# Attention of a sandwich layer on 8 cores: q, k and v projected transposed, scores on tiles of 32 rows by 64 columns, loads from two queues, residual in one step

## The chip, the cores and the metric

The kernel runs on the 8 cores of one Trainium2 chip. No core talks to another: each owns 512 of the 4096 tokens and recomputes what it needs of its neighbours. A core has TensorE (PE; PEld is its weight load), VectorE (DVE), ScalarE (ACT), GpSimd (POOL) and SyncE (SP), which work from queues of their own and meet at semaphores. The metric is the device time of the slowest core, in microseconds.

## The reference

x is (2, 2048, 512), all in f32.

```python
x = x + layernorm(attention(layernorm(x)))
x = x + layernorm(ffn(layernorm(x)))

def attention(x):                 # 16 heads of 32, 4 kv heads, window 128, 16 meta keys
    q, k, v = x @ Wq + bq, *(x @ Wkv + bkv)
    q, k = rope(q), rope(k)       # pairs (2i, 2i+1) rotated by the position
    # a query sees itself and the 127 tokens before it, and tokens 0 to 15, causally
    return softmax(q @ k.T / sqrt(32)) @ v @ Wo + bo

def ffn(x):                       # 8 experts of width 128, the best 2 a token, and one shared
    w = top2(softmax(x @ gate_w.T))            # rescaled to sum 1
    return sum(w[e] * (gelu(x @ wd[e].T + bd[e]) @ wu[e].T + bu[e])) + shared(x)
```

## The kernel before

A core works on tiles of 128 tokens: four own ones, a halo (the 128 tokens ahead) and a set for the meta keys, the 16 tokens repeated eight times. Each set is normalised, turned by TensorE (x_transposes, L399), and split into a high part (rounded to the fast fp32r type) and a low part, the rest. A product is then three products, high by high, high by low and low by high (`terms`, L406). With x as the stationary operand, q, k and v come out with tokens on the partitions. Rope is done in three steps by VectorE and GpSimd (L1205, L971, L980, L983). For a score product at full precision q and k are each split and stacked four deep, 128 rows a head, and every head is turned by TensorE (`head_transposes`, L441). Scores (L468) are then one fp32r matmul a head:

```python
nc.tensor.matmul(s_bank[j][:, 0:KEYS], qT[:, h, :], kT[:, g, :], start=True, stop=True)
```

with KEYS = 272, the 16 meta keys and two tiles. VectorE adds the mask and takes the negated maximum (L1274), ScalarE the exponential with its row sum (L763); both read the score banks, s_bank0 to 3. The probabilities are turned (L476) into the three t banks, copied out by VectorE (L1260) and ScalarE (L728), and multiplied with v in four column tiles (L502); the meta keys go apart (L1013 gathers them, L483 turns, L510 multiplies). y is scaled by the inverse sums, which POOL widens (L1023) and TensorE turns (L490), split, and multiplied by Wo. Bias, layernorm and residual follow: VectorE normalises attn into attn_n (L1161), POOL or VectorE adds it to x (L1034, L1313), and a second layernorm gives the rows of the expert part (L526).

All order is written out by hand: each engine's queue is a list of calls, in a loop over tiles and, within, over the four groups of heads. TensorE does scores of group g, a projection of the next tile, heads of this one, and p transposes of the tile before. A table, TURNS, gives each use of a t bank its turn. The banks must be empty before the next use, the third after.

The experts' half starts with `down` (L617), first on the first 256 tokens of experts 0 to 5, between the last steps of attention, then on the last 256. The router's logits (L600) go to VectorE, which ranks the experts and writes weights to comb_rows (L1461 to L1498); these are turned (L627), copied to combT and spread over the partitions (L637). `up` (L644) and the last layernorm end the kernel.

All loads but one come from SP's queue, x of the first tile ahead, then the identity, the meta and halo rows, Wkv, Wq in halves, biases and tables. The expert weights wd and wu are asked for once the attention's raw weights and q are done with.

## Time and profile before

| | |
|---|---|
| time, median of 3 runs | 186.49 us (184.56 to 193.34) |
| profiled execution, span of the slowest core (5) | 182.9 us; the page gives no time of its own for it beside the span |
| spans of the 8 cores | 178.5 to 182.9 us |
| PE busy | 156.1 us (85%) |
| DVE busy | 134.5 us (74%) |
| ACT busy | 95.1 us (52%) |
| POOL busy | 82.9 us (45%) |
| moved by DMA | 12.46 MB |

Busy is the time in which an engine has an instruction under way. Matmuls are pipelined, so their single durations are longer than their spacing. The chain of waits, followed back from the last instruction, gives the spacing. An engine can be busy and still not set the end; which does is told by the chain and by what ended each idle time.

### The profile page before, as it was taken

To read this page: it belongs to the slowest core of one execution; us is meant where nothing else is said; L and a number is where in the kernel's file an instruction comes from. 1 tells how busy PE (TensorE), PEld (TensorE's weight loads), DVE (VectorE), ACT (ScalarE), POOL (GpSimd) and SP (SyncE) were. 2 spreads that over 40 slices of the span, in tenths; PEclk is the share of its full clock that TensorE was granted. 3 is DMA by queue.
4 is the path that set the end of the run, shared out by engine and by line. 5 is a ranking of instruction groups with operands and counts; after the bars stand their busy time and mean duration, and the time that the engine had idled before them with its cause. 6 is when DMAs were issued, how large, how long until landed. Compare 5 with 4: busy or idle time off the path is not lost.

```text
span 182.9 us, 2835 instructions; the slowest of 8 cores (178.5 to 182.9 us)
## 1 busy us (share of the span) xinstructions
PE 156.1 (85%) x928; PEld 126.0 (69%) x928; DVE 134.5 (74%) x348; ACT 95.1 (52%) x238; POOL 82.9 (45%) x105
## 2 busy tenths in 40 slices
PE   0278858979978999999999999999949999999950
PEld 0166837957876389848864857999939888887830
DVE  2658698889899978988799998875982330448673
...
DMA packets 5358, 12.46 MB, mean 68 GB/s; under 512 B 1120, under 2 KB 2144, under 8 KB 5088
## 3 DMA queue, kind: packets, MB, share of 16 engines
...
q0 software_dynamic: 144, 0.52, 1.0%
q8 instruction: 8, 0.13, 0.3%
...
HBM read 11.23 MB, written 1.05 MB: 67 GB/s over the span
## 4 chain that ended last, share of the span: by engine, by line
PE 55%; DVE 22%; DMA 7%; ACT 4%; POOL 4%; SPq 3%; issue 3%; POOLq 1%; ACTq 0%
PE t_bank L406 9%; PE t_bank L644 9%; DMA sin_sb<-sin 7%; PE s_bank L617 7%; PE t_bank L476 6%; PE t_bank L441 5%; DVE s_bank L1274 4%; PE t_bank L617 4%; ACT probs L763 3%; PE y_bank L644 2%; PE s_bank L468 2%; PE y_bank L502 2%; DVE rope_b L1205 2%; DVE pT L1260 2%; PE y_bank L406 2%
## 5 line engine op out<-in xcount | busy, mean ns | idle before, releaser
L763 ACT ACTIVATE probs<-s_bank,neg_max 128x272 f32<-128x272 f32 x64 | 30.4, 491 | 4.4 <-DVE neg_max L1274 4.3
L1274 DVE CUSTOM_DVE_ANT_0 s_bank<-s_bank,mask_sb 128x272 f32<-128x272 f32 x64 | 26.2, 470 | 1.4 <-PE s_bank L468 1.3
L1128 POOL TENSOR_TENSOR wu_lo<-wu_raw,wu_hi 128x512 fp32r<-128x512 f32 x6 | 7.7, 1290 | 27.1 <-ACT wu_hi L728 27.1
L476 PE MATMUL t_bank<-ident_sb,probs 128*128 128x128 f32 x128 | 17.9, 275 | 1.5 <-ACT probs L763 1.1
L468 PE MATMUL s_bank<-kT,qT 128*128 128x272 f32 x64 | 16.8, 349 | 1.9 <-ACT probs L763 1.1
L476 PEld LDWEIGHTS t_bank<-ident_sb,probs 128*128 128x128 f32 x128 | 14.2, 141 | 4.3 <-issue 2.4
L468 PEld LDWEIGHTS s_bank<-kT,qT 128*128 128x128 f32 x64 | 10.4, 196 | 5.8 <-ACT probs L763 4.0
L763 ACT ACTIVATION_READ_ACCUMULATOR probs<-s_bank,neg_max 128x1 f32 x64 | 13.3, 208 | 0.0
L728 ACT ACTIVATE pT<-t_bank 128x512 f32<-128x512 f32 x17 | 10.2, 604 | 4.8 <-PE t_bank L476 4.7
L1509 DVE TENSOR_TENSOR h_sb<-g_sb,s_bank 128x512 f32<-128x512 f32 x8 | 5.4, 684 | 9.6 <-PE s_bank L637 9.6
L617 PE MATMUL s_bank<-x2T_hi,wd_hi 128*128 128x256 f32 (+1 forms) x36 | 11.8, 327 | 0.0
L399 PE MATMUL t_bank<-ident_sb,xn 128*128 128x128 f32 x20 | 4.5, 364 | 8.3 <-DVE xn L1161 8.3
L617 PE MATMUL s_bank<-x2T_lo,wd_hi 128*128 128x256 f32 (+1 forms) x36 | 11.4, 317 | 0.0
L1260 DVE COPY pT<-t_bank 128x512 f32<-128x512 f32 x15 | 10.2, 683 | 1.6 <-PE t_bank L476 1.6
L617 PE MATMUL s_bank<-x2T_hi,wd_lo 128*128 128x256 f32 (+1 forms) x36 | 11.4, 317 | 0.0
L441 PE MATMUL t_bank<-ident_sb,q_stack 128*128 128x128 f32 x64 | 10.4, 301 | 0.4 <-POOL q_stack L1000 0.4
L644 PE MATMUL t_bank<-wu_hi,h_hi 128*128 128x512 f32 x27 | 10.7, 395 | 0.0
L644 PE MATMUL t_bank<-wu_hi,h_lo 128*128 128x512 f32 x27 | 10.6, 392 | 0.0
L644 PE MATMUL t_bank<-wu_lo,h_hi 128*128 128x512 f32 x27 | 10.6, 391 | 0.0
L1330 DVE TENSOR_TENSOR wd_lo<-raw,wd_hi 128x512 fp32r<-128x512 f32 x9 | 7.7, 874 | 3.6 <-ACT wd_hi L728 3.6
L1514 DVE TENSOR_TENSOR h_lo<-h_sb,h_hi 128x512 fp32r<-128x512 f32 x8 | 5.6, 711 | 6.0 <-ACT h_hi L728 5.9
L1000 POOL TENSOR_TENSOR q_stack<-rope_a,q_stack 128x512 f32<-128x512 f32 x6 | 8.8, 1482 | 2.3 <-ACT q_stack L728 2.3
...
## 6 DMA issues: line engine op xcount, KB each, us to landing
...
```

The lines of the kernel that those rows point to most:

```text
L406: last = nc.tensor.matmul(bank[:, 0:w.shape[2]], lhs[:, c, :], w[:, c, :], start=start and c == 0, stop=stop and c == KC - 1)
L441: last = nc.tensor.transpose(bank[:, j * P:(j + 1) * P], stack[:, first + j, :, :].rearrange("p s d -> p (s d)"), ident[:, :])
L468: nc.tensor.matmul(s_bank[j][:, 0:KEYS], qT[:, h, :], kT[:, g, :], start=True, stop=True).then_inc(s_full, 1)
L476: last = nc.tensor.transpose(bank[:, j * P:(j + 1) * P], keys, ident[:, :])
L617: last = nc.tensor.matmul(down_bank(e)[:, cols], w[:, e % DOWN_BUFS, c, :], x[:, c, cols], start=(i == 0), stop=(i == 3 * KC - 1))
L644: last = nc.tensor.matmul(u_bank[j][:, :], h[:, e % BUFS, tok], w[:, e % BUFS, :], start=(e == 0 and n == 0), stop=(e == UNITS - 1 and n = ...
L728: return nc.scalar.activation(out, in_, ACT.Copy)
L763: nc.scalar.activation(probs[:, h, :], s_bank[j][:, 0:KEYS], ACT.Exp, bias=neg_max[:, h:h + 1], scale=-1.0, accum_out=row_sum[:, h:h + 1]) ...
L1000: nc.gpsimd.tensor_tensor(lo, rows, hi, ALU.subtract).then_inc(qk_lo_ready, 1)
L1128: nc.gpsimd.tensor_tensor(wu_lo[:, e % BUFS, :], wu_raw[:, e, :], wu_hi[:, e % BUFS, :].bitcast(F32), ALU.subtract).then_inc(wu_lo_ready, 1)
L1260: nc.vector.tensor_copy(pT[:, g, s, :], psum_of(use)[:, :]).then_inc(emptied[use[0]], 1)
L1274: nc.vector.tensor_tensor_reduce(out=s_bank[j][:, 0:KEYS], in0=s_bank[j][:, 0:KEYS], in1=mask_sb[:, t, :], scale=-SCALE, scalar=3e38, op0= ...
```

## The change

The projections take the weights as the stationary operand and the turned x as the moving one, so that q, k and v come out transposed, with head and dimension on the partitions. The tokens lie in one row of 688 columns: halo, meta, then blocks of 64 with the 16 meta tokens repeated in between, so that each block of 64 queries finds its 208 keys (16 meta and three blocks) side by side. The weights are laid out by the host: part r of q holds head r of each kv group. Rope runs over the columns; the neighbour in a pair is fetched by a shuffle of partitions, in the PSUM bank on VectorE for the first keys and queries, otherwise by ScalarE (copy with bias), VectorE (shuffle) and POOL (three products and sums).

Scores are plain f32 matmuls with 32 rows (one head's dimension) and 64 columns (a block of queries), placed with tile_position at one of 4 x 2 places of the array; a bank holds one kv group. A chunk is 128 queries by four heads, one of each group; there are 16. The keys of a chunk are turned in two pieces, 128 and 80. The meta keys need no steps of their own. v is turned once a block. Values are 16 matmuls of 256 columns a tile.

The first loads are dealt to two queues: ACT's brings the identity and the first k and q weights. ACT normalises five of the six input sets. The residual takes attn times its inverse deviation plus x in one step, and leaves the mean's share (shift_attn) to be added by ScalarE (shift_x) in the experts' half. The router ranks two tiles at a time, the first two between the layernorms of the last tiles, and the comb rows are turned after all the half products. The bias rows of `up` are split in fewer steps.

```diff
+META_AT = [128, 336, 544]
+META_STRIDE = META_AT[1] - META_AT[0]
+BLOCK_AT = [144, 208, 272, 352, 416, 480, 560, 624]
+WIDTH = 688
+WIDE = META_AT[0] + len(META_AT) * META_STRIDE
+WINDOW = META + 3 * HALF
+REST = WINDOW - P
+WINDOW_AT = [0, 64, 128, 208, 272, 336, 416, 480]
...
+            sp.dma_start(x_all[:, 0, :], ins["x_rows"][0]).then_inc(ld_halo, 16)
+            sp.dma_start(x_all[:, 1, :], ins["x_rows"][1]).then_inc(ld_x0, 16)
+            sp.dma_start(x_meta[:, :], ins["x_meta"]).then_inc(ld_meta, 16)
+            sp.dma_start(x_all[:, 2, :], ins["x_rows"][2]).then_inc(ld_x1, 16)
+            sp.dma_start(w_raw[:, Q_PART + 1, :, :], ins["w_q"][:, 1]).then_inc(ld_w[Q_PART + 1], 16)
+            sp.dma_start(b_col[:, :, :], ins["b_col"]).then_inc(ld_bcol, 16)
+            sp.dma_start(cs[0][:, :, K_COLS[0]], ins["cs0"][:, :, K_COLS[0]]).then_inc(ld_cs0[0], 16)
...
+            def projection(use, m, cols, newest):
+                bank, n = take(*use), cols.stop - cols.start
+                pe.wait_ge(xTh_ready, newest + 1)
+                pe.wait_ge(w_hi_ready, m + 1)
                 for c in range(KC):
...
+                    nc.tensor.matmul(bank[:, 0:n], w_hi[:, m, c, :], xT_hi[:, c, cols], start=(c == 0), stop=False)
+                wait_emptied(pe, ("xT", newest))
+                for c in range(KC):
+                    nc.tensor.matmul(bank[:, 0:n], w_hi[:, m, c, :], xT_lo[:, c, cols], start=False, stop=False)
+                pe.wait_ge(w_lo_ready[m], 1)
+                for c in range(KC):
+                    last = nc.tensor.matmul(bank[:, 0:n], w_lo[:, m, c, :], xT_hi[:, c, cols], start=False, stop=(c == KC - 1))
+                last.then_inc(t_full, 1)
...
+                    pe.wait_ge(q_first, t + 1)
+                for g in range(KV):
+                    if c and g % 2 == 0:
+                        pe.wait_ge(exp_done, (c - 1) * KV + g + 2)
+                    head = slice(g * HD, (g + 1) * HD)
+                    for h in range(2):
+                        b = 2 * t + h
+                        at = BLOCK_AT[b] - Q_GROUPS[group].start
+                        last = nc.tensor.matmul(s_bank[g][h * HALF:(h + 1) * HALF, 0:WINDOW], qT[head, r, group, at:at + HALF],
+                                                kT[head, WINDOW_AT[b]:WINDOW_AT[b] + WINDOW], start=True, stop=True,
+                                                tile_position=(g * HD, h * HALF))
+                    last.then_inc(s_full, 1)
...
-                if g == 0:
-                    wait_emptied(pe, ("kT", t + FIRST_SET if t else HALO_SET))
-                for j in range(REP):
-                    h = g * REP + j
-                    if t or g:
-                        pe.wait_ge(exp_done, t * HEADS + h - REP + 1)
-                    nc.tensor.matmul(s_bank[j][:, 0:KEYS], qT[:, h, :], kT[:, g, :], start=True, stop=True).then_inc(s_full, 1)
...
-            def values(t, s):
...
-                v_tile = t + 1 if s == own_slot(t) else t
-                for g in range(KV):
-                    nc.tensor.matmul(y_bank[HD * g:HD * (g + 1), :], v_sb[:, v_tile, g * HD:(g + 1) * HD], pT[:, g, s, :],
-                                     start=(s == 0), stop=False, tile_position=(0, HD * g), skip_group_check=True)
...
+                y_rows = y_bank[:, :].rearrange("p (r q) -> p r q", r=REP)
+                for h in range(2):
+                    b = 2 * t + h
+                    for s, (v, pT, keys_in) in enumerate(((v_main, pT_main, P), (v_rest, pT_rest, REST))):
+                        for g in range(KV):
+                            head, at = slice(g * HD, (g + 1) * HD), g * P + h * HALF
+                            last = nc.tensor.matmul(y_rows[head, :, h * HALF:(h + 1) * HALF], v[0:keys_in, b, head], pT[0:keys_in, :, at:at + HALF],
+                                                    start=(s == 0), stop=(s == 1), tile_position=(0, g * HD), skip_group_check=True)
+                            if h and s:
+                                last.then_inc(y_full, 1)
...
-            scores(0, 0)
-            query_heads(0, 3)
-            kv_product(FIRST_SET + 1)
-            x_transposes(FIRST_SET + 2)
...
+            for c in SLOTS:
+                scores(c)
+                if c % REP == 1 and c > REP:
+                    inverse_transposes(c // REP - 1)
+                    values(c // REP - 1)
+                if c:
+                    p_transposes(c - 1)
+                if c == 0:
+                    keys(1)
+                if c < 2:
+                    queries(c + 2)
+                if c == 2:
+                    value_rows(0)
+                if c == 3:
+                    value_transposes(0)
+                if c == 4:
+                    x_transposes(4)
+                    x_transposes(5)
+                if c == 5:
+                    keys(2)
+                if c in (6, 7, 8, 9):
+                    queries(c - 2)
+                if c == 10:
+                    x2_transposes(0)
+                if c in (6, 12, 15):
+                    out_product(c // 5 - 1)
+                if c == 8:
+                    value_rows(1)
+                if c == 9:
+                    value_transposes(1)
 
...
-                if e == SPLIT_DOWN - 2:
-                    combine_turn()
                 down(e, last_tiles)
+            combine_turn()
...
+            def normalise_in(n):
+                if n in SET_OF[2:]:
+                    wait_full(act, ("xT", SET_OF[SET_OF.index(n) - 2]))
+                rows = rows_of(n)
+                act.wait_ge(shifted_in, SHIFTED.index(n) + 1)
+                nc.scalar.activation(xn_rows(n), x_rows(n), ACT.Identity, bias=shift_in[0:rows, n:n + 1], scale=rs_in_sb[0:rows, n:n + 1]).then_inc(xn_ready[n], 1)
...
+            act.dma_start(ident[:, :], ins["ident"]).then_inc(ld_eye, 16)
+            act.dma_start(w_raw[:, K_PART, :, :], ins["w_kv"][:, K_PART]).then_inc(ld_w[K_PART], 16)
+            act.dma_start(w_raw[:, Q_PART, :, :], ins["w_q"][:, 0]).then_inc(ld_w[Q_PART], 16)
...
+            def shift_x(j):
+                act.wait_ge(attn_shift, j + 1)
+                act.wait_ge(xn2_ready, j + 1)
+                nc.scalar.activation(x_own[:, j, :], x_own[:, j, :], ACT.Identity, bias=shift_attn[:, j:j + 1], scale=1.0).then_inc(shifted_x[j], 1)
 
...
+            def rope(out, rows, swap, cos, sin, swapped, n, roped):
+                steps.mark(nc.gpsimd.tensor_tensor(out, rows, cos, ALU.mult))
+                pool.wait_ge(swapped, n)
+                steps.mark(nc.gpsimd.tensor_tensor(swap, swap, sin, ALU.mult))
+                steps.wait()
+                nc.gpsimd.tensor_tensor(out, out, swap, ALU.add).then_inc(roped, 1)
...
+            def rope_in_bank(use, m, out, cols, roped, at=0):
...
+                steps.mark(nc.vector.scalar_tensor_tensor(out, x, b_col[:, 0, m:m + 1], table[:, 0, :], ALU.add, ALU.mult))
+                steps.wait()
+                steps.mark(nc.vector.stream_shuffle(x, x, SWAP))
+                steps.wait()
+                steps.mark(nc.vector.scalar_tensor_tensor(x, x, b_col[:, 1, m:m + 1], table[:, 1, :], ALU.add, ALU.mult))
+                steps.wait()
+                nc.vector.tensor_tensor(out, x, out, ALU.add).then_inc(roped, 1)
...
-            def attn_out(t):
-                if t >= 2:
-                    wait_full(dve, ("x2T", t - 2))
-                normalise(attn_n[:, t % 2, :], attn[:, t % 2, :], "attn", rs_attn, t + 1, attn_n_ready)
-            def last_residual():
-                t = TILES - 1
-                dve.wait_ge(attn_n_ready, t + 1)
-                nc.vector.tensor_tensor(x_own[:, t, :], attn_n[:, t % 2, :], x_own[:, t, :], ALU.add).then_inc(x1_ready, 1)
+            def residual(t):
+                _, mv, _, rs = stats["attn"]
+                dve.wait_ge(rs_attn, t + 1)
+                nc.vector.scalar_tensor_tensor(x_own[:, t, :], attn[:, t % 2, :], rs[:, 0:1], x_own[:, t, :], ALU.mult, ALU.add).then_inc(x1_ready, 1)
+                nc.vector.tensor_scalar(shift_attn[:, t:t + 1], mv[:, 0:1], rs[:, 0:1], -1.0, ALU.mult, ALU.mult).then_inc(attn_shift, 1)
 
             def variance_x1(t):
                 dve.wait_ge(x1_ready, t + 1)
...
+            router_logits(0)
             out_bias(last)
             variance_attn(last)
+            down_low(4)
             x2_low(last - 1)
-            attn_out(last)
-            last_residual()
+            residual(last)
             variance_x1(last)
+            down_low(5)
             xn2_out(last)
+            router_ranks(0)
             x2_low(last)
             up_low(0, wu_lo_ready)
```

In the loop over the groups TensorE's queue was this in the kernel before, for half a tile (s_bank holds scores, q_stack is q in parts, t_bank takes what is turned or projected):

```order
L468 MATMUL s_bank<-kT,qT 128x272 x4
L406 MATMUL t_bank<-w_hi,xT_hi 128x512 x4
L406 MATMUL t_bank<-w_lo,xT_hi 128x512 x4
L406 MATMUL t_bank<-w_hi,xT_lo 128x512 x4
L441 MATMUL t_bank<-ident_sb,q_stack 128x128 x4
L476 MATMUL t_bank<-ident_sb,probs 128x128 x8
L468 MATMUL s_bank<-kT,qT 128x272 x4
L406 MATMUL t_bank<-w_hi,xT_hi 128x256 x4
L406 MATMUL t_bank<-w_hi,xT_lo 128x256 x4
L406 MATMUL t_bank<-w_lo,xT_hi 128x256 x4
L441 MATMUL t_bank<-ident_sb,q_stack 128x128 x4
L476 MATMUL t_bank<-ident_sb,probs 128x128 x8
```

In the changed kernel chunks 7 and 8 stand at that place:

```order
L418 MATMUL s_bank<-kT,qT 64x208 x8
L427 MATMUL t_bank<-ident_sb,probs 128x128 x4
L431 MATMUL t_bank<-ident_sb,probs 80x128 x4
L369 MATMUL t_bank<-xT_hi,w_hi 128x272 x4
L372 MATMUL t_bank<-xT_lo,w_hi 128x272 x4
L375 MATMUL t_bank<-xT_hi,w_lo 128x272 x4
L418 MATMUL s_bank<-kT,qT 64x208 x8
L427 MATMUL t_bank<-ident_sb,probs 128x128 x4
L431 MATMUL t_bank<-ident_sb,probs 80x128 x4
L369 MATMUL t_bank<-xT_hi,w_hi 128x272 x4
L372 MATMUL t_bank<-xT_lo,w_hi 128x272 x4
L375 MATMUL t_bank<-xT_hi,w_lo 128x272 x4
```

The head transposes (q_stack) are gone, scores are eight small matmuls in place of four, and a chunk has two lots of p transposes (128 and 80 keys) and one projection of 272 columns.

At the start VectorE had this between the low part of the halo and the first maxima:

```order
L1181 TENSOR_TENSOR xT_lo<-t_bank,xT_hi 128x512
L1197 TENSOR_TENSOR probs<-s_bank,b_qkv 128x128
L1199 TENSOR_TENSOR v_sb<-s_bank,b_qkv 128x128
L1205 TENSOR_TENSOR probs<-probs,sin_sb 128x64 x2
L1238 TENSOR_TENSOR probs<-probs 128x16x32
L1243 TENSOR_TENSOR q_stack<-rope_a,q_stack 128x8x64 x2
L1188 TENSOR_TENSOR qk<-y_bank,b_qkv 128x512
L1248 CAST qT<-t_bank 128x512
L1205 TENSOR_TENSOR rope_b<-qk,sin_sb 128x256 x2
L1161 TENSOR_SCALAR xn<-x_own,mv_in,rs_in 128x512
L1274 ISA s_bank,neg_max<-s_bank,mask_sb 128x272
```

In the changed kernel it is this, from the low parts of x to the first maxima:

```order
L1026 TENSOR_TENSOR xT_lo<-t_bank,xT_hi 128x4x128 x2
L1026 TENSOR_TENSOR xT_lo<-t_bank,xT_hi 128x4x3x16
L1026 TENSOR_TENSOR xT_lo<-s_bank,xT_hi 128x4x2x64
L1036 SCALAR_TENSOR_TENSOR kT<-s_bank,b_col_sb,cs_sb 128x272
L1038 STREAM_SHUFFLE s_bank<-s_bank 128x272
L1040 SCALAR_TENSOR_TENSOR s_bank<-s_bank,b_col_sb,cs_sb 128x272
L1042 TENSOR_TENSOR kT<-s_bank,kT 128x272
L1036 SCALAR_TENSOR_TENSOR qT<-y_bank,b_col_sb,cs_sb 128x128
L1038 STREAM_SHUFFLE y_bank<-y_bank 128x128
L1040 SCALAR_TENSOR_TENSOR y_bank<-y_bank,b_col_sb,cs_sb 128x128
L1042 TENSOR_TENSOR qT<-y_bank,qT 128x128
L1057 STREAM_SHUFFLE q_swap<-q_rows 128x272
L1076 ISA s_bank,neg_max<-s_bank,mask_sb 128x208
```

The splits and stacks are gone. Rope of the first keys and queries (SCALAR_TENSOR_TENSOR, STREAM_SHUFFLE) is done in the bank, and the shuffle for the second queries stands before the first maxima.

On TensorE, the turning of the router's rows stood between two lots of half products:

```order
L617 MATMUL t_bank<-x2T_hi,wd_lo 128x256
L617 MATMUL t_bank<-x2T_lo,wd_hi 128x256
L627 MATMUL s_bank<-ident_sb,comb_rows 32x128 x4
L617 MATMUL t_bank<-x2T_hi,wd_hi 128x256
L617 MATMUL t_bank<-x2T_hi,wd_lo 128x256
L617 MATMUL t_bank<-x2T_lo,wd_hi 128x256
```

Now it stands behind the last of them:

```order
L542 MATMUL t_bank<-x2T_hi,wd_hi 128x256
L542 MATMUL t_bank<-x2T_hi,wd_lo 128x256
L542 MATMUL t_bank<-x2T_lo,wd_hi 128x256
L551 MATMUL s_bank<-ident_sb,comb_rows 64x128 x4
L559 MATMUL s_bank<-combT,pick_sb 128x512
L542 MATMUL s_bank<-x2T_hi,wd_hi 128x512
L542 MATMUL s_bank<-x2T_hi,wd_lo 128x512
```

The matmuls of two experts' halves (24) are now ahead of the turn, and spread follows at once.

## Rows read from the trace of the kernel before

**Rows 1.** Busy time by stretch: us, each engine with its instructions, granted clock, DMA share, GB/s.

```profile
0.00:33.80 33.80, 20.03 (x100) 17.00 (x101) 23.22 (x49) 10.19 (x16) 15.51 (x22) 0.95 0.63 169
33.80:111.00 77.20, 73.36 (x474) 54.49 (x473) 69.20 (x212) 59.49 (x181) 43.43 (x62) 0.98 0.17 62
125.30:143.30 18.00, 15.43 (x105) 14.29 (x104) 12.07 (x32) 8.98 (x15) 6.22 (x5) 0.91 0.10 29
143.30:171.60 28.30, 28.30 (x124) 22.89 (x123) 12.58 (x18) 10.73 (x18) 7.74 (x6) 1.00 0.00 1
```

**Rows 2.** The chain that ended last, 66 to 83 us: start us, us, what.

```profile
66.16 2.78 PE t_bank L406 x12
...
70.45 0.50 PE s_bank L468 x4
70.95 1.43 PE t_bank L406 x12
...
72.82 0.87 PE t_bank L476 x8
...
79.43 1.85 PE y_bank L502 x16
81.28 1.05 PE y_bank L510 x2
```

**Rows 3.** Timeline of the start: start us, us, engine, line, instruction, [idle before <-releaser].

```profile
3.47 0.69 DVE L1152 BATCH_NORM_STATS2 st_in<-x_own 128x6 f32<-128x512 f32 x1 [3.47 <-DMA x_own<-x]
...
11.48 1.22 PE L406 MATMUL s_bank<-w_hi,xT_hi 128*128 128x256 f32 x4 [0.98 <-ACT xT_hi L728]
...
12.50 1.05 PE L406 MATMUL s_bank<-w_hi,xT_lo 128*128 128x256 f32 x4
...
20.70 0.69 DVE L1181 TENSOR_TENSOR yT_lo<-t_bank,yT_hi 128x512 fp32r<-128x512 f32 x1 [1.58 <-DMA sin_sb<-sin]
...
27.73 1.19 PE L406 MATMUL y_bank<-w_hi,xT_lo 128*128 128x512 f32 x4 [2.55 <-DVE xT_lo L1181]
...
29.39 1.93 PE L441 MATMUL t_bank<-ident_sb,probs 128*128 128x128 f32 x8 [0.47 <-DVE probs L1238]
...
33.80 0.74 PE L468 MATMUL s_bank<-kT,qT 128*128 128x272 f32 x4
```

**Rows 4.** Timeline of TensorE, 107 to 109 us.

```profile
107.52 0.60 PE L483 MATMUL t_bank<-ident_sb,meta_probs 128*64 128x128 f32 x4
108.05 1.50 PE L502 MATMUL y_bank<-pT,v_sb 128*32 128x512 f32 x12
```

**Rows 5.** Timeline of VectorE and ScalarE at 34 us, then two groups of instructions.

```profile
34.69 0.48 DVE L1274 CUSTOM_DVE_ANT_0 s_bank<-s_bank,mask_sb 128x272 f32<-128x272 f32 x1
...
35.09 0.48 DVE L1274 CUSTOM_DVE_ANT_0 s_bank<-s_bank,mask_sb 128x272 f32<-128x272 f32 x1
...
35.35 0.48 ACT L763 ACTIVATE probs<-s_bank,neg_max 128x272 f32<-128x272 f32 x1
...
35.81 0.49 ACT L763 ACTIVATE probs<-s_bank,neg_max 128x272 f32<-128x272 f32 x1
...
L1260 DVE COPY pT<-t_bank 128x512 f32<-128x512 f32 x15 | 10.2, 683 | 1.6 <-PE t_bank L476 1.6
...
L1000 POOL TENSOR_TENSOR k_stack<-rope_a,k_stack 128x256 f32<-128x256 f32 x3 | 2.2, 739 | 0.7 <-ACT k_stack L728 0.7
```

**Rows 6.** The router: the turn's group with its idle time, then the chain.

```profile
L627 PE MATMUL s_bank<-ident_sb,comb_rows 128*32 128x128 f32 x4 | 1.0, 414 | 2.6 <-DVE comb_rows L1498 2.6
...
120.47 1.41 PE t_bank L617 x12
...
135.43 1.03 PE s_bank L627 x4
136.46 3.89 PE t_bank L617 x24
```

1457 lines of the change are left out of this document (627 added, 830 removed).

## The prediction, made before the changed kernel had run

> **What bounds the kernel now.** I read first the busy time by stretch, then the chain that ended last in order of time, then the timeline where the chain changes hands. By stretch [rows 1] the program has four parts. Up to 33.8 us, where the first scores start, TensorE is busy for 20.0 us of 33.8. From there to 111.0 us (attention, up to the first product of the experts) it is busy for 73.4 of 77.2 us, VectorE for 69.2, ScalarE for 59.5: TensorE sets the pace and two others are close behind. From 125.3 to 143.3 us (the router) TensorE is busy for 15.4 of 18.0 us at a granted clock of 0.91. From 143.3 us on it is full, and the change leaves that work alone.
>
> The chain gives TensorE's prices at the full clock [rows 2]: q product 2.78 us for 12 x 512 columns (0.45 ns a column), k/v product 1.43 for 12 x 256, four scores of 272 columns 0.50, eight 128x128 transposes 0.87, values 1.85 for 16 records of 32 columns' width, meta values 1.05. The start is no chain of matmuls. The first q projection waits for w_lo and tables, rope goes by three engines, and q and k are split and turned before a score can run [rows 3].
>
> **The start.** Today: x is there at 3.47; the k/v matmuls from 11.48 run at the lower clock, 1.2 GHz (four 256-column ones from 11.48 to 12.50, 0.25 each, where 1.43/12 = 0.12 is the full one, 2.4 GHz); tables at 20.7; heads turned from 29.39 to 33.8; scores at 33.80 [rows 3]. In the change the chain is: halo statistics 3.5 to 4.6; the second tile's to 5.7; ScalarE normalises both by 8; xT_high of four sets, two w_high and the third normalise (0.6 to 0.8 each) run one after the other on ScalarE to 12.9, with the fourth transposes at 11.1 to 12.2 (their times are those of today's rows for the same shapes). Then keys(0), 12 x 272 columns, at the lower clock (0.25 each): 12.2 to 15.2. queries(0) to 18.2 at worst, its rope in the bank (four VectorE steps of 0.3 to 0.4) to 19.9. **Scores at 20**, against 33.8: 13.8 us sooner. No heads are turned and no halves made on the way. Best end 17.5 (clock up sooner), worst 27 (a late load or shared VectorE time).
> Loads: until then the change needs 1.9 MB by its tile sizes, where the tables of today come last of 3.2 MB, at 20.7 [rows 3]; at the same rate that is about 12 us, ahead of the use. The Trainium skill (Trainium Kernel Development and Optimization, Key Constraints) says that loads issued from several engines share the same DMA engines and save issue time alone. By that the second queue is worth three issues; the sum above takes nothing from it.
>
> **The loop, TensorE.** 16 chunks (a tile's 128 queries by 4 heads, one of each kv group) replace 16 groups.
> - Scores: 8 matmuls of 32 rows x 64 columns, 208 moving columns, plain f32, per chunk. Unknown. The nearest row is that of the values: 16 records in 1.85 us, four side by side in column tiles, so about 0.46 us for a round of four at 512 columns, or 0.9 for both records [rows 2]. One score matmul alone would be 0.9 x 208/512 = 0.37. All eight together 0.4 a chunk, four together 0.75, one after the other 3.0. I take 0.9: two rounds and the seams. It costs 14.4 where today has 8.0 (64 x 0.125).
> - Seams: between transposes and column tiles the trace has about 0.1 us (107.52 + 0.44 to 108.05) [rows 4]. The skill (TensorEngine Tiling (Array Packing), Key Properties) says that a change of tiling mode drains TensorE, and this change has some 40 such switches in place of 8. The row puts them at 4 us in all, which the 0.9 holds. By that rule they could be dearer; 16 us at 0.4 more each is rival 4.
> - p transposes 15 x 0.87 = 13.1. Projections in the loop (15 groups' worth: k 144 + 272, v 416 + 272, six q of 272 columns, 12 matmuls each) 15.2. Value transposes 1.8, x and x2 transposes 1.3, inverses 1.3. Values 3 x 1.9 (16 of 256 columns in four rounds). Out products 3 x 2.8 = 8.4. Sum with the scores: **61 us**. Gone are 88 head transposes (9.7 us), 16 meta ones (1.8), and about 1 us a tile of values.
>
> **The loop, VectorE.** A maximum is repeated each 0.40 us today; from 272 to 208 columns, at 0.85 ns a column (683 at 512, 480 at 272), 0.35 [rows 5]: 64 x 0.35 = 22.4. Copies of pT_rest 15 x 0.68 = 10.2. Rope in the bank 3.2, swaps 3.2, statistics 6 x 1.1, the rest 11.7 (copies, low parts, out_bias, residual, y). Sum **57**. The swap is a shuffle that no row shows: bounds 0.28 (the 512-column copy less 480 columns) and 0.68 (that copy itself). I take 0.4, from its 272 columns.
> **ScalarE**: exponentials 64 x 0.43 = 27.5 (0.46 apart today at 272 columns [rows 5]), pT_main 9, the rest 17: **54**. It gets the normalising and the widened inverses. **POOL**: 8 ropes of three 272-column steps at 0.75 to 0.8 (0.739 at 256 [rows 5]), 19 us. They are hidden, except before chunks 1 to 3, where swap, sine and sum (2 us) lie between a projection and its scores.
>
> Three engines now have 54 to 61 us of work, in 16 chunks coupled by the s banks. So the sum is made chunk by chunk, taking the longest. TensorE's is 1.77 + its extras, VectorE's 2.0 + extras. From chunk 0 to 15: 5.6 (rope on VectorE before the second maxima), 3.5, 4.1, 2.9, 2.8, 5.6, 6.1, 4.1, 5.8, 6.5, 3.0, 2.9, 4.6, 4.5, 3.9, 4.6, in all 70.5. Scores of groups 2 and 3 wait for the last exponential of the chunk before with everything behind them on TensorE; I add 2.5 for that. **73 us**: the loop ends at 93. Then x2, p and inverse transposes, the copy that the values wait for, and the values: 4.3. The first expert product starts at 97.3, today at 110.95 [rows 1]: **13.7 sooner**. Weights for it are asked for in chunk 10 (about 68 us) and land some 10 us later, in time. The residual step spares one VectorE or POOL step a tile, hidden in the loop and, in the last tile, under the five first halves: nothing.
>
> **The router.** TensorE waits 2.6 us for comb_rows and then runs 24 matmuls in 3.89 us, where 12 take 1.41 elsewhere [rows 6]: stall 2.6, half clock 1.1, 0.5 for the turn. The change ranks two tiles while VectorE waits for x2T and turns the rows after all twelve half products. VectorE's rows get ready about as long after the last x2T as now, the half products end there too, and the combT copy (0.6) and its seam now stand bare, about 1 us. Gain **3.5** (0 to 5). shift_x adds four ScalarE steps of 0.6 in a stretch where it is busy for 10.7 of 28.3 us [rows 1]: nothing; if it were late, the sum to the output would be late by as much.
>
> **Sum.** 182.9 (span) - 13.7 - 3.5 = 165.7. The three runs shown have a median of 186.49, 3.6 above the profiled span, and I add that: **169 us**. A measurement here can tell 2%: under 182.8 is faster, over 190.2 slower.
>
> **Rivals.**
> 1. Row tiles do not overlap: a chunk's scores take 3.0, 34 us more on TensorE. About 28 of it is exposed (chunks 10 and 11 have room). 169 + 28 = 197, slower. It turns at 0.9 + 21/16 = 2.2 us a chunk. Against it: column tiles overlap [rows 2]. For it: no row shows row tiles, and here neighbours share a bank. 0.08.
> 2. The clock. After 2.55 us of idling the eight head transposes from 29.39 took 1.93 and not 0.87, and the router's stall did the same [rows 2, 3, 6]. The loop would leave TensorE idle for some 12 of 73 us, mostly in gaps under 1 us. If a fifth of the loop ran at half clock, 6 to 9 us: 177. The skill (TensorE: Matmul & The Clock Gate, The HAM clock gate) calls the low clock the default that activity lifts, and these rows agree. 0.13.
> 3. The start gains half: ScalarE's chain and the POOL ropes make it 26 to 27. 176. 0.12.
> 4. The coupling is worse than 2.5 us: three t banks take four or five uses a chunk, in-order queues add 1 us a chunk, or each seam costs 0.5 and not 0.1. 185, no change. 0.09.
> 5. It overlaps better: scores 0.5, start at 18, stalls hidden. 160. 0.13.
> The forecast keeps 0.45, its own range 163 to 174.
>
> **Numbers.** Faster: the forecast, 2, 3 and 5, nearly all: 0.82. Within 2%: rival 4 and the tails of 2 and 3: 0.10. Slower: 0.08. The range 157 to 184 leaves out rival 1, half of rival 4 and the far end of rival 5.
>
> **What would show it.** First scores near 20 us (17.5 to 27). Score records of a chunk within 0.9 us of each other. 4.6 us a chunk, with no engine over 90% in the loop. Granted clock at 0.95 or more there. The first expert product near 97 and no 2.6 us gap before the comb turn. Wrong would be: scores that start one after the other, POOL ropes as the releaser of the first chunks beyond 2 us each, or a start past 27.

## The result: 170.7 us, faster by 8%, and the profile after

The changed kernel takes 170.74 us (median of four runs, 170.02 to 171.11) against 185.98 for the kernel before, run beside it (184.56 to 193.34); the ratio is 0.921, with a 95% interval of 0.915 to 0.927. The forecast was 169. The profiled execution has a span of 169.1 us and took 170.88. In some executions one or more cores hold a lower granted clock for a while and the time comes out longer; ratios are taken from executions that are not slow in this way as a whole, though one or two such cores can be in them, and where too few were left there is no ratio.

The page of the changed kernel: busy time and share of the span by engine, the slices of the granted clock, two DMA queues, and the chain by line.

```profile
PE 140.3 (83%) x1124; PEld 113.6 (67%) x1124; DVE 108.7 (64%) x352; ACT 91.2 (54%) x240; POOL 60.3 (36%) x70
...
PEclk9999999998799999999999999999999999999998
...
q1 hardware_dynamic: 4160, 10.92, 21.2%
q10 hardware_dynamic: 432, 0.59, 2.0%
...
PE t_bank L566 9%; PE s_bank L542 9%; DMA x_all<-x_rows 6%; ACT probs L690 6%; POOL w_lo L882 4%; PE y_bank L457 3%; PE s_bank L418 3%; PE t_bank L542 3%; PE y_bank L566 2%; PE t_bank L427 2%; PE t_bank L369 2%; PE t_bank L375 2%; PE t_bank L372 2%; PE t_bank L431 2%; PE t_bank L467 2%
```

In the chain the first entry after the products is a load of x, and the third a weight's low half on POOL: both belong to the start. Busy time by stretch of the same core 5, columns as in [rows 1]: the start, its first chunks, the rest of the loop, the two stretches around the router, the full experts' part, the end.

```profile
0.00:22.80 22.80, 10.42 (x57) 9.51 (x58) 10.32 (x30) 8.28 (x13) 7.49 (x13) 1.00 0.86 215
22.80:31.00 8.20, 6.76 (x76) 5.72 (x76) 7.35 (x34) 5.66 (x21) 6.93 (x8) 1.00 0.21 73
31.00:99.20 68.20, 61.47 (x641) 44.93 (x641) 49.14 (x185) 48.96 (x159) 26.22 (x31) 0.97 0.22 71
99.20:115.40 16.20, 15.28 (x116) 14.38 (x116) 14.10 (x39) 4.92 (x10) 5.33 (x7) 1.00 0.08 20
115.40:129.60 14.20, 13.49 (x98) 12.69 (x99) 9.19 (x31) 7.87 (x14) 1.80 (x2) 1.00 0.11 35
129.60:157.80 28.20, 28.20 (x124) 22.85 (x124) 11.52 (x18) 13.19 (x22) 8.31 (x6) 1.00 0.00 1
```

By the events that end each part (the stretches above are rounded to a tenth or two), core 5 in both:

| part | before | predicted | after |
|---|---|---|---|
| start, to the first scores | 33.8 | 20.0 | 22.8 |
| loop, to the first expert product | 77.2 | 77.3 | 76.3 |
| first expert product to first up product | 32.2 | 28.7 | 30.3 |
| from there to the end | 39.7 | 39.7 | 39.7 |
| span | 182.9 | 165.7 | 169.1 |
| median of the runs over that span | 3.6 (of 186.49) | 3.6 | 1.6 |

So 13.8 us went, 11 of them ahead of the first scores. The loop, though wholly rewritten, takes the same time within 1 us. Over the eight cores the first scores lie between 20.7 and 22.8 us (30.7 to 33.8 before), the loop takes 76.1 to 77.0 and the third part 30.3 on every core.

**Scores.** Timeline of TensorE at one chunk; 16 records are eight matmuls.

```profile
50.20 0.61 PE L418 MATMUL s_bank<-kT,qT 32*64 32x208 f32 x16
50.73 0.65 PE L427 MATMUL t_bank<-ident_sb,probs 128*128 128x128 f32 x4
51.23 0.60 PE L431 MATMUL t_bank<-ident_sb,probs 128*80 128x128 f32 x4
```

The next instruction starts 0.54 us after the first record. The first records of all eight start within 0.05 us of one another, and the second ones, 0.23 us later, likewise; a record lasts 0.37 us on average. So the eight places overlap, across heads and across the two halves of a bank.

**The start.** Timelines of VectorE (two of the statistics, each released by a load of x) and of POOL.

```profile
4.25 0.69 DVE L993 BATCH_NORM_STATS2 st_in<-x_all 128x6 f32<-128x512 f32 x1 [4.25 <-DMA x_all<-x_rows]
...
7.73 0.69 DVE L993 BATCH_NORM_STATS2 st_in<-x_all 128x6 f32<-128x512 f32 x1 [2.39 <-DMA x_all<-x_rows]
```

```profile
17.34 3.76 POOL L882 TENSOR_TENSOR w_lo<-w_raw,w_hi 128x512 fp32r<-128x512 f32 x3 [2.26 <-ACT w_hi L639]
23.91 1.28 POOL L882 TENSOR_TENSOR w_lo<-w_raw,w_hi 128x512 fp32r<-128x512 f32 x1 [2.82 <-ACT w_hi L639]
25.15 0.77 POOL L890 TENSOR_TENSOR qT<-q_rows,cs_sb 128x272 f32<-128x272 f32 x1
...
26.72 0.75 POOL L894 TENSOR_TENSOR qT<-qT,q_swap 128x272 f32<-128x272 f32 x1
27.43 1.27 POOL L882 TENSOR_TENSOR w_lo<-w_raw,w_hi 128x512 fp32r<-128x512 f32 x1
```

The chain at the start goes back to one load, asked for at 2.1 us and landing at 12.1, and the next piece of it is that load's statistics.

```profile
2.12 9.98 DMA x_all<-x_rows
...
12.12 0.70 DVE st_in L993
...
14.99 1.13 PE s_bank L360 x4
```

The fourth transposes start at 15.0, where I had 11.1. On POOL there is an idle time of 2.82 us before 23.91, put down to a high half of a weight. That weight was not late. L881 waits for a count of m + 1, the number of the part, while ScalarE makes the value part (number 1) last and after `empty_queries(1)`. So the low half of the last query weight waits for a weight that it does not use.

### The profile page after: what moved, and what is told of

Read it like the earlier page. It is cut to its first block, busy times and chain, and to the rows that moved or that the text cites. A ratio compares the mean times of both kernels' runs of the same rounds, so it can differ in the third digit from the quotient of the medians.

```text
span 169.1 us, 3157 instructions; the slowest of 8 cores (166.8 to 169.1 us)
## 1 busy us (share of the span) xinstructions
PE 140.3 (83%) x1124; PEld 113.6 (67%) x1124; DVE 108.7 (64%) x352; ACT 91.2 (54%) x240; POOL 60.3 (36%) x70
## 4 chain that ended last, share of the span: by engine, by line
PE 53%; ACT 13%; DVE 10%; POOL 10%; DMA 6%; issue 5%; SPq 1%; POOLq 1%; ACTq 0%; DVEq 0%
PE t_bank L566 9%; PE s_bank L542 9%; DMA x_all<-x_rows 6%; ACT probs L690 6%; POOL w_lo L882 4%; PE y_bank L457 3%; PE s_bank L418 3%; PE t_bank L542 3%; PE y_bank L566 2%; PE t_bank L427 2%; PE t_bank L369 2%; PE t_bank L375 2%; PE t_bank L372 2%; PE t_bank L431 2%; PE t_bank L467 2%
## 5 line engine op out<-in xcount | busy, mean ns | idle before, releaser
L690 ACT ACTIVATE probs<-s_bank,neg_max 128x208 f32<-128x208 f32 x64 | 27.4, 439 | 15.7 <-DVE neg_max L1076 13.2
L1076 DVE CUSTOM_DVE_ANT_0 s_bank<-s_bank,mask_sb 128x208 f32<-128x208 f32 x64 | 22.1, 404 | 2.9 <-PE s_bank L418 2.8
L418 PE MATMUL s_bank<-kT,qT 32*64 32x208 f32 x256 | 13.0, 370 | 5.1 <-ACT probs L690 2.8
L1067 DVE COPY pT_rest<-t_bank 80x512 f32<-80x512 f32 x16 | 10.9, 680 | 5.4 <-PE t_bank L431 5.3
L431 PE MATMUL t_bank<-ident_sb,probs 128*80 128x128 f32 x64 | 10.1, 283 | 1.7 <-ACT v_main L639 1.7
L639 ACT ACTIVATE pT_main<-t_bank 128x512 f32<-128x512 f32 x16 | 9.6, 599 | 1.9 <-PE t_bank L427 1.9
L427 PE MATMUL t_bank<-ident_sb,probs 128*128 128x128 f32 x64 | 10.4, 286 | 0.0
L427 PEld LDWEIGHTS t_bank<-ident_sb,probs 128*128 128x128 f32 x64 | 6.8, 141 | 4.9 <-issue 4.9
L882 POOL TENSOR_TENSOR w_lo<-w_raw,w_hi 128x512 fp32r<-128x512 f32 x6 | 7.6, 1278 | 5.1 <-ACT w_hi L639 5.1
L1129 DVE TENSOR_TENSOR wd_lo<-wd_raw,wd_hi 128x512 fp32r<-128x512 f32 x9 | 6.5, 733 | 4.1 <-ACT wd_hi L639 4.0
## 6 DMA issues: line engine op xcount, KB each, us to landing
x_all<-x_rows SPq DMA_DIRECT2D x1, 512.0 KB, 10.4
```

The lines of the kernel that those rows point to most:

```text
L418: last = nc.tensor.matmul(s_bank[g][h * HALF:(h + 1) * HALF, 0:WINDOW], qT[head, r, group, at:at + HALF], kT[head, WINDOW_AT[b]:WINDOW_AT[ ...
L427: last = nc.tensor.transpose(bank[:, g * P:(g + 1) * P], probs[:, c % 2, g, 0:P], ident[:, :])
L431: last = nc.tensor.transpose(bank[0:REST, g * P:(g + 1) * P], probs[:, c % 2, g, P:WINDOW], ident[:, :])
L639: return nc.scalar.activation(out, in_, ACT.Copy)
L690: nc.scalar.activation(probs[:, c % 2, g, :], s_bank[g][:, 0:WINDOW], ACT.Exp, bias=neg_max[:, c % 2, g:g + 1], scale=-1.0, accum_out=row_ ...
L882: nc.gpsimd.tensor_tensor(w_lo[:, m, :, :], w_raw[:, m, :, :], w_hi[:, m, :, :].bitcast(F32), ALU.subtract).then_inc(w_lo_ready[m], 1)
```

## The experiments

Twelve kernels ran, four at a time on one chip each: e1 to e4, e5 to e8, e9 to e12. Ratios are to the kernel before, run beside them on the same chip.

### The start: a false wait and the order of the loads

e1 replaces `w_hi_ready, m + 1` on TensorE and POOL by `w_hi_ready, W_TURN[m]`, the turn in which ScalarE makes the part. 

> The waits for the high parts of the weights count by the part's number, while ScalarE makes the value part last; so the low part of the fourth query part waits for the value part, which is behind a copy of queries. Here each wait counts by the true turn; nothing else changes. Theory A (POOL's chain sets chunks 1 to 3): POOL's 2.8 us of waiting before 23.9 us goes, the scores of chunk 1 start 2 to 2.8 us sooner (25 in place of 27.5) and the time falls by 1.5 to 2.5 us, ratio to the changed kernel about 0.99. Theory B (the loop is bound later by TensorE and ScalarE and takes it up): chunk 1 sooner, time the same within 0.5 us.

Measured: the second chunk starts 3.6 us after the first (4.8 before the edit), but chunk 6 27.2 us after it (27.4). On six cores the loop takes 76.1 to 76.2 us, against 76.1 to 76.4 on the six cores of the changed kernel with a like clock. The stall is gone and its time is not: the interval from the third to the fourth chunk grows from 3.8 to 4.7 us. Where the clock holds the false wait costs at most 0.2 us, as Theory B has it. The two other cores took 80.0 us at a low clock (below). This was no exception: in five of the six executions of e1 some cores took over 3 us more than the fastest, and the median is 173.68 us, so there is no ratio, and the mended wait is not shown to help the kernel as a whole.

e2 asks for the rows of x first in both queues, e3 puts all early loads on SyncE's queue in order of use:

```
-            act.dma_start(ident...)      # e3: these three
-            act.dma_start(w_raw[K_PART]) #     go to sp, in turn
-            act.dma_start(w_raw[Q_PART])
```

> Both queues load x rows first: halo, meta and the second tile on SyncE's, the first tile and the identity on ScalarE's, weights behind them. Theory A (the two queues share the DMA engines, and weights not needed yet delay the x rows to 7.7 and 12.1 us): first tile lands by 5, second by 8, first scores at about 20 in place of 22.8, time 2 to 3 us less. Theory B (the start is bound by ScalarE's chain and not by loads): first scores within 1 us of 22.8, time the same.

> The loads of the ScalarE queue are put into SyncE's, in the order halo, first tile, identity, meta, second tile, k weights, two q weights. Theory A (a second queue adds no bandwidth): x rows land sooner than with two queues (first tile by 5.5, second by 8), k weights later (10 to 11), first scores at 21 to 23, time within 1.5 us of the changed kernel, rather below it. Theory B (the second queue is what made the start short): first scores at 25 or later, time 2 us or more above.

Measured: e2 168.55 us, ratio 0.911 (0.906 to 0.916); e3 169.46, ratio 0.913 (0.907 to 0.919). First scores over the cores: 18.8 to 20.4 in e2, 18.6 to 20.0 in e3, 20.7 to 22.8 in the changed kernel. The last statistics of the start begin at 8.0 to 8.5 in e3 and at 10.4 to 12.1 in the changed kernel. The first tile's statistics begin at 4.3 to 4.8 in e3 and at 7.1 to 8.4 in the changed kernel. In e3, core 5:

```profile
4.36 0.68 DVE L993 BATCH_NORM_STATS2 st_in<-x_all 128x6 f32<-128x512 f32 x1
...
8.39 0.67 DVE L993 BATCH_NORM_STATS2 st_in<-x_all 128x6 f32<-128x512 f32 x1
```

So the second queue did not shorten the start; it held up x by 2 to 3 us, since identity and weights were moved beside it. Theory A holds in both in the main; e3's start comes sooner than its 21 to 23. Since e2 still has two queues and its ratio is the same, it is the order that matters, not the number of queues. In e3 the forecast's 20 us is reached.

### The loop: who sets its pace

e4 issues each score matmul twice. 

> Every score matmul is issued twice in a row on the same place of the array. The second of a pair can't run beside the first. A chunk's scores take 0.54 us now for 16 records. If the eight places overlap, doubling adds 0.4 to 0.6 us a chunk on TensorE, 6 to 9 us in all; if they ran one after the other it could not be 0.54 to begin with. Theory A (TensorE sets the pace of most chunks): time 5 to 8 us more. Theory B (ScalarE's and VectorE's chain sets it): under 3 us more.

Measured: 173.79 us, ratio 0.940 (0.935 to 0.945). A chunk's 32 records take 0.95 to 1.02 us. The added 0.42 x 16 = 6.7 us of TensorE work lengthen the loop from 76.4 to 79.7 us on all eight cores, by half. By the ratios the time is some 3.5 us above the changed kernel's, between the two theories.

e5 is the changed kernel again, beside e6, e7 and e8. 

> The changed kernel unaltered, as the yardstick for the three runs beside it. Theory: the same ratio to the kernel before as first measured, 0.921, about 170.5 us, first scores near 22.8 us and the first expert product near 99.2. Rival: the ratio moves by over 1% from chip to chip, in which case the small differences of the runs beside it can only be read against this run.

Measured: 170.46 us, ratio 0.921 (0.917 to 0.926). Loop 76.2 to 76.8.

```
 e6: in0=s_bank[g][:, WINDOW // 2:WINDOW], in1=mask_sb[:, c // REP, WINDOW // 2:WINDOW]
 e7: activation(probs[:, c % 2, g, WINDOW // 2:WINDOW], s_bank[g][:, WINDOW // 2:WINDOW], ...)
```

> The masked maxima look at the right 104 of the 208 columns of each window only, so each of the 64 VectorE steps should fall from a pace of 0.33 us to about 0.22 (the other half is left unmasked, and the output is not the reference's). That takes some 7 us of VectorE's 49 in the loop. Theory A (no engine binds the loop alone; the round scores, maxima, exponentials, transposes binds as a chain, and four maxima stand in it one behind the other): the last maximum of a chunk is about 0.45 us earlier, and half to all of it is seen per chunk: 3 to 6 us less in all. Theory B (my chunk sums: VectorE longest in only a few chunks, TensorE in the others): under 2.5 us. Theory C (TensorE alone binds): nothing, within 0.7 us.

> The exponentials read and write the right 104 of the 208 columns only (the left half of the probabilities is zero throughout, set once before the first load, and the output is not the reference's). Each of the 64 ScalarE steps should fall from a pace of 0.41 us to 0.30 to 0.33, about 6 us of ScalarE's 49 in the loop. Theory A (the chain of a chunk binds): 2 to 5 us less, as for the maxima, since the next scores wait for the exponentials. Theory B (chunk sums, ScalarE never the longest): under 1.5 us. If both short versions gain about half of what they take away, the loop is bound by the round and not by an engine.

Groups of the two operations at full length (changed kernel, core 5, 31.0 to 99.2 us), then shortened (core 1, the loop): busy us, mean ns, idle time.

```profile
L690 ACT ACTIVATE probs<-s_bank,neg_max 128x208 f32<-128x208 f32 x56 | 24.0, 440 | 13.6 <-DVE neg_max L1076 11.2 <-PE t_bank L438 2.4
L1076 DVE CUSTOM_DVE_ANT_0 s_bank<-s_bank,mask_sb 128x208 f32<-128x208 f32 x56 | 19.3, 403 | 2.9 <-PE s_bank L418 2.8
```

```profile
L1076 DVE CUSTOM_DVE_ANT_0 s_bank<-s_bank,mask_sb 128x104 f32<-128x104 f32 x52 | 12.3, 294 | 4.7 <-PE s_bank L418 4.7
```

```profile
L690 ACT ACTIVATE probs<-s_bank,neg_max 128x104 f32<-128x104 f32 x56 | 19.0, 350 | 14.6 <-DVE neg_max L1077 12.0 <-PE t_bank L438 2.5
```

Measured: the maxima's pace falls from 0.33 to 0.22 us, 7 us in all; the loop becomes 75.4 to 76.4 us on seven cores, 0.7 to 0.9 less than at a like clock, and the ratio is 0.922 (0.916 to 0.929), no difference: the eighth core had a low clock, took 78.1 us and was the slowest. The exponentials' pace falls from 0.41 to 0.32, some 6 us in all; the loop takes 74.2 to 75.6, typically 1.8 less, and the ratio is 0.910 (0.906 to 0.915), 2 us less. For each microsecond of work added, the loop takes 0.5 more on TensorE; for each taken away it gives back 0.3 on ScalarE and 0.1 on VectorE. No engine binds alone. That TensorE binds in about half the time and ScalarE in a third is a reading of these shares, not shown chunk by chunk. For the maxima Theory B holds (under 2.5 us; Theory C's 0.7 is just passed). For the exponentials the gain just reaches the 2 us of Theory A, but as a third of what was taken away: one round that binds as a whole would have given back half or more in both.

### The residual in one step

e8 goes back to two:

```
+ VectorE: attn = (attn - mean) * rs
+ POOL (VectorE in the last tile): x_own = attn + x_own
- VectorE: x_own = attn * rs + x_own;  shift_attn = -mean * rs
- ScalarE: shift_x(j)
```

> The residual as before the change: VectorE normalises the attention rows, POOL adds them to x (VectorE does so for the last tile), and ScalarE's later shifting step is gone; all else as in the changed kernel. Theory A (the prediction's term, nothing): within 0.7 us of the changed kernel. Theory B (the one-step form spares the POOL step of 1.67 us between normalising and the statistics of x1, which stands in the chain of the third tile, close to the experts' start): 0.5 to 2 us slower. Theory C (the one-step form takes 1.23 us in the loop against 0.55 for normalising alone, and ScalarE's four shifts fall away): up to 1 us faster.

Measured: 175.46 us, ratio 0.945 (0.939 to 0.952): 4 to 5 us slower than the changed kernel. On the three cores that keep their clock the loop takes 78.5 to 78.6 us and the router part 30.8, 2.1 and 0.5 more than in the changed kernel, so 2.6 us are the step's own. VectorE of e8, core 1, and below it the same place in e5, core 1:

```profile
60.40 0.87 DVE L1112 TENSOR_SCALAR attn<-attn,mv_attn,rs_attn 128x512 f32<-128x512 f32 x1
62.68 0.69 DVE L996 BATCH_NORM_STATS2 st_x<-x_all 128x6 f32<-128x512 f32 x1 [1.41 <-POOL x_all L880]
63.41 0.18 DVE L998 BATCH_NORM_AGGREGATE mv_x<-st_x 128x2 f32<-128x6 f32 x1
63.62 0.15 DVE L1000 TENSOR_SCALAR ve_x<-mv_x 128x1 f32<-128x1 f32 x1
63.70 0.68 DVE L1070 COPY pT_rest<-t_bank 80x512 f32<-80x512 f32 x1
```

```profile
60.55 1.12 DVE L1109 SCALAR_TENSOR_TENSOR x_all<-attn,rs_attn,x_all 128x512 f32<-128x512 f32 x1
...
61.72 0.68 DVE L993 BATCH_NORM_STATS2 st_x<-x_all 128x6 f32<-128x512 f32 x1
```

TensorE's waits in e8, core 1, 62 to 71 us: line waited for, us in total, times, longest.

```profile
PE t_bank L438 <- DVE pT_rest L1070: 1.2, 1, 1.2
```

The statistics wait 1.41 us for POOL's sum. Behind them in VectorE's queue stands the copy of a t bank, and TensorE wants that bank for the inverses: 1.2 us idle. The second tile's step does the same at 92 us, before the out product (0.9 us). In the changed kernel neither wait is there, and the two intervals are 1.1 us shorter each. Theory B had the sign, but not the size (0.5 to 2 us), and only the 0.5 us in the router part can be its chain of the last tiles; 2.1 us come, in the first and second tile, of what was queued behind.

### The clock

The other 2 us of e8 are the clock. Five of its cores show it; core 5, by stretches (columns as in [rows 1]; the clock is the third number from the right):

```profile
70.00:74.00 4.00, 2.74 (x41) 1.75 (x39) 3.35 (x15) 3.19 (x12) 3.23 (x4) 1.00 0.03 7
74.00:78.00 4.00, 4.00 (x34) 2.23 (x35) 3.44 (x16) 3.14 (x13) 0.14 (x1) 0.63 1.04 359
78.00:82.00 4.00, 4.00 (x15) 3.33 (x14) 1.24 (x6) 2.37 (x9) 0.00 (x0) 0.52 0.97 327
82.00:86.00 4.00, 4.00 (x55) 2.42 (x57) 2.53 (x10) 1.39 (x5) 0.00 (x0) 1.00 1.04 336
```

Between 70 and 75.9 us stand two chunks with nothing beside scores and transposes (10 and 11, counted from 0); TensorE is busy for 2.74 of 4 us and is then held at about 1.2 GHz for some 7 us, the out product among them. The same place cost cores 2 and 5 of e1 2.4 us; a second fall, at 91 to 95 us, cost them 1.4 more (loop 80.0). The experts' weights load at the same time at full share, so there were two suspects. e12 is e8 with `p_transposes(c - 1, 2 if c in (10, 11, 12, 13) else 1)`. 

> The kernel with the residual in two steps, and the transposes of the probabilities issued twice at four chunks (10 to 13), same inputs, same outputs: about 0.9 us of added TensorE work a chunk in the stretch where it is busy for only 2.7 of 4 us. With the two steps five of eight cores showed a granted clock of 0.5 to 0.6 from 74 to 82 us. Theory A (the low clock follows from the light stretch ahead of it): no core shows it, the loop takes 78.5 to 80 us on all cores, and the time is 0 to 2 us below that of the two-step kernel (175.5) in spite of the added work. Theory B (the low clock has another cause): some cores still show it and the time is 1 to 3 us above.

Core 0 of e12, whose chunks lie nearest in time to those of the rows above:

```profile
70.00:74.00 4.00, 3.58 (x48) 2.58 (x36) 3.56 (x16) 3.18 (x12) 2.91 (x4) 1.00 0.23 48
74.00:78.00 4.00, 3.87 (x44) 2.98 (x41) 3.29 (x15) 3.03 (x13) 0.00 (x0) 1.00 0.91 373
78.00:82.00 4.00, 4.00 (x31) 3.21 (x36) 0.93 (x4) 2.07 (x8) 0.00 (x0) 1.00 1.00 340
```

Later in the same core:

```profile
88.00:92.00 4.00, 2.64 (x28) 1.73 (x28) 2.62 (x11) 2.78 (x10) 2.54 (x2) 0.93 0.01 5
92.00:96.00 4.00, 3.93 (x15) 3.01 (x14) 3.74 (x14) 2.09 (x9) 0.55 (x1) 0.64 0.00 0
```

Measured: from 73 to 83 us all eight cores show 1.00, under the same DMA share, so the load alone does not bring the low clock. But all eight fall later, between 91 and 101 us, for 4 us or, on two of them, 7 to 8, behind chunks that were not filled and leave TensorE as light (2.64 of 4 us on core 0); in e8 two cores fell there. The loop takes 81.1 to 83.5 us on the eight cores. The time is 177.34 us, ratio 0.959 (0.955 to 0.963), 2.5 us above e8 by the ratios. So Theory A is right of the place that was filled, as far as eight cores of one profile can tell, and wrong of the loop and the time, which came out as Theory B had them: the filling moved the fall and did not remove it. A light stretch doesn't bring the low clock each time: the changed kernel has the same 2.7 us of 4 and no core fell at 70 to 83 us in either of its two profiles, though by the cores' times (172.0 us at a mean clock of 0.955) one did in one of its ten executions.

The fall also goes with the mended wait. Where e1's edit is in the kernel (e1, e10, e11), 18 of 20 executions have cores that took over 3 us more than the fastest; in the changed kernel, e2 and e3, without it, 4 of 18. No run separates the edit from the chip and from chance, so the cause stays open.

A second place, at 38 to 46 us, falls on all cores of the changed kernel. Its core 5:

```profile
38.00:40.00 2.00, 1.53 (x22) 0.83 (x20) 1.80 (x8) 2.00 (x5) 0.00 (x0) 1.00 0.03 8
40.00:42.00 2.00, 0.80 (x4) 0.73 (x5) 0.36 (x3) 2.00 (x7) 1.26 (x1) 0.79 0.00 0
42.00:44.00 2.00, 2.00 (x18) 1.67 (x21) 0.69 (x1) 2.00 (x7) 1.09 (x1) 0.50 0.00 0
```

ScalarE is full there (2.00 of 2.00): two high halves of Wo of 1 us, widened inverses and value copies meet in chunks 3 to 5. TensorE waits 1.67 us for v_main and goes on at half clock. On three cores of e1 and of e2, and on all of e4, the clock holds here. A fall of some 4 us costs next to nothing: the loop takes 76.1 us on those cores of e1 and e2 and 76.1 to 76.4 on the others. One of some 8 us costs about 0.8.

### The router

e9 turns the rows ahead of the last two half products, and ranks the first two tiles after the last `x2_low`. 

> The router's order as before the change: the rows are turned between the half products, ahead of the last two, and the first two tiles are ranked after the last low half of x and two low weights. The rest is the changed kernel. Theory A (the prediction's term): TensorE waits again for the rows with no work it may take, some 2 to 2.6 us, with part of the work behind it at the lower clock; 2 to 4 us longer from the first expert product to the first up product (30.3 us in the changed kernel, 32.4 before). Theory B (much of the gain was another stretch's): under 1.5 us.

```profile
122.83 0.63 PE L551 MATMUL s_bank<-ident_sb,comb_rows 128*64 128x128 f32 x4 [2.23 <-DVE comb_rows L1179]
```

Measured: 172.6 us, ratio 0.932 (0.929 to 0.936), 2 us more than e5's ratio. The stall is 2.2 us on all cores; the line is core 3's. From the first expert product to the first up product five cores take 31.6 us and three 33.1; these three run the products behind the stall at half clock. Against 30.3 in the changed kernel the order is worth 1.3 us where the clock holds (Theory B) and 2.8 where it falls (Theory A). Core 2 is one of the three:

```profile
118.00:122.00 4.00, 2.06 (x18) 1.86 (x16) 3.53 (x21) 2.53 (x4) 0.00 (x0) 1.00 0.01 2
122.00:126.00 4.00, 3.70 (x19) 3.71 (x20) 1.50 (x4) 3.27 (x7) 0.00 (x0) 0.59 0.02 4
```

In the changed kernel the turn is followed by a bare copy, as foreseen:

```profile
125.06 0.60 PE L551 MATMUL s_bank<-ident_sb,comb_rows 128*64 128x128 f32 x4
126.34 0.50 PE L559 MATMUL s_bank<-combT,pick_sb 128*128 128x512 f32 x1 [0.68 <-ACT combT L639]
```

### Putting it together

e10 has e3's loads, e1's turns, and the value weight's low half and the second tile's first rope put behind more urgent work. e11 adds edits between attention and the router: `combine_turn()` ahead of the last half product, `logits(1)` and `router_logits(0)` later, `residual(last)` and two `down_high` earlier.

> The early end mended in three ways: all early loads on SyncE's queue in order of use; each wait for a high weight half by its true turn; on POOL the low half of the value weights after the third ropes, and on VectorE the rope of the second tile's first queries two chunks later. Theory A (gains ahead of the loop count in full, those in its first chunks are absorbed, as e1 showed): scores at 19.2, first expert product 76.0 to 76.4 later, 2 to 2.5 us less than the changed kernel: 168.2. Theory B (the chunks now run free): 3.5 to 4.5 us less, 166.3.

> The same, and in the stretch after attention: the router's rows are turned ahead of the last half product, which then covers their copy; the second tile's logits go behind the last out product; the last residual step no longer stands behind another tile's low half, and ScalarE makes two high halves earlier. Theory A: the 30.3 us from the first expert product to the first up product fall by the bare 0.68 us of the copy and by up to 0.5 us more, to 29.2 to 29.7, since TensorE is busy for all but 1.6 us of that stretch. Rival: the turn now waits for the rows itself and the gain is under 0.3 us.

Measured: e10 171.57 us (167.64 to 181.19), with no ratio; in its profile three cores had the low clock at 72 to 80 us (loop 78.3 to 79.8). The other five take 164.8 to 165.4 us, against 167.4 to 168.6 for the cores of e5: first scores 18.6 to 19.3, loop 75.9 to 76.8. That is 2.6 us at the start and 0.3 in the loop: 2.9 us, nearer to Theory A's 2 to 2.5 than to Theory B's. But in five of its six executions some cores fell, and the median shows none of the gain. e11 has 171.57 us and a ratio of 0.927 (0.922 to 0.932), no better than the changed kernel. Where the clock holds, its router part takes 29.6 us, 0.7 less, just the bare copy. But my order made a new wait, of 1.13 us, of the third tile's logits for VectorE's sums at 107 us, and on five cores the clock then fell and the part took 30.8. Neither combined kernel is shown to beat e2, the best that ran: 168.55 us, ratio 0.911.

## Why the prediction came out as it did

**The total** is off by 1.7 us, and that it is so near is in part luck. The span came out 3.4 us above the 165.7 of the sum (start 2.8 and router 1.6 too long, loop 1.0 shorter), and the median lies 1.6 us over the span where I had taken the 3.6 of the kernel before, which gives 2.0 back. That the gain is at the start is shown by the times of the events on all cores; no run undoes the parts of the new start one by one.

**The start (13.8 us forecast, 11.0 on core 5).** The mechanism, no heads turned and no halves made, agrees with the timeline; the term was too large by 2.8, on the other cores by 0.7 to 1.9. The step that failed is "about 12 us, ahead of the use". The last of those rows lands at 12.1 us on core 5, where in e3 their statistics begin by 8.5. I had summed bytes against the tables' time and not asked when each row of x lands. e3 shows the rest of the sum sound: with x in time, 18.6 to 20.0. On the second queue I had written that it is worth three issues, and that the sum takes nothing from it. By the Trainium skill (Trainium Kernel Development and Optimization, Key Constraints) queues of several engines share the same DMA engines; e2 and e3 agree, 20.7 to 22.8 us against 18.8 to 20.4 and 18.6 to 20.0: bytes that go beside x delay x.

**Scores (0.9 us a chunk forecast, 0.54 measured).** The low bound of 0.4 was nearer. I took two rounds of four from the column tiles; all eight go together. That is 5.8 us less TensorE work in 16 chunks. Rival 1 falls. **Seams**: four 128-column transposes behind scores take 0.49 us to the next start and four ahead of scores 0.53, where 0.44 is usual: 0.05 and 0.09 a switch against 0.1 forecast. What a switch may cost within the 0.54 of the scores is not separated, but 0.4 more each, as for rival 4, is out of the question. The drain on a change of mode that the Trainium skill states (TensorEngine Tiling (Array Packing), Key Properties) is not contradicted, but shows as no more than 0.1 us here.

**The loop (77.3 forecast, 76.3 measured).** Of the 15 intervals between chunks the sums hold for 14 within 1.1 us, and miss the fifth by 3.0 (5.8 us, not 2.8). I had let ScalarE's Wo halves stand under other work there; ScalarE is full and TensorE waits for it. The half clock behind the wait is not the reason: on a core of e1 whose clock held, the fifth and sixth interval are 12.1 us together, as in the changed kernel, where 8.4 was forecast. The 14 others sum to 2.7 us less than forecast, to which the cheaper scores fit. The 15 together are 66.3 us where the sums give 65.9, so the 2.5 us that I added for the coupling did not show; from the last scores to the first expert product it was 10.1 us, where 11.4 with these 2.5 was forecast. The sign "no engine over 90% in the loop" holds only nearly: TensorE has 61.5 of 68.2 us. The maxima's pace was 0.33 where 0.35 was taken, the shuffle of 272 columns 0.46 by its record and 0.36 to the next start where 0.4 was taken.

**POOL.** The 2 us before chunks 1 to 3 were its own steps alone. The queue ahead of them, five low halves and a false wait, was not in the working. It sets when chunk 1 starts, 4.8 us after the first, and still under the 5.6 that I had for VectorE's rope there; e1 shows that, where the clock holds, next to nothing of it reaches the end.

**The residual ("nothing").** The weakest step: it is worth 2.6 us by e8, and up to 5 with the clock. I looked at the POOL step as time on an engine with room, not at what stood behind the instruction that waits for it on VectorE. With the old steps the new loop takes 78.5 us, longer than the old kernel's 77.2. VectorE's one step takes 1.23 us in the loop, on average, against 0.75 at 99 us, where POOL is idle.

**The router (3.5 forecast, 1.9 on core 5).** The stall of 2.6 became a bare copy of 0.68 (1 us forecast). What was wrong is that core 5 of one profile stood for all: with the old kernel this part takes 30.7 us on four cores, where the clock holds, and 32.2 to 33.6 on the others; now it is 30.3 on all. So where the clock holds the part is only 0.4 us shorter, and the rest is the clock's fall that no longer comes. The order itself is worth 1.3 us by e9; the difference went back earlier: the last out product now stands behind the second tile's logits and the last residual behind two VectorE low halves, so the last x2T comes 16.2 us after the first expert product where it came after 15.0. That was not in the working.

**Rival 2 (the clock)** was the right worry in the wrong place: the loop stayed at 0.97, but in e1, e8 and e10 single cores lost 2 to 4 us in it. The Trainium skill (TensorE: Matmul & The Clock Gate, The HAM clock gate) has activity lift the clock. The falls shown here agree: they come behind 2.74 busy us of 4 in e8, 2.64 of 4 in e12, 2.06 of 4 in e9 and 0.80 of 2 in the changed kernel. But the like stretch passes on other cores without a fall, which activity alone does not tell apart.
